# State-space stage: states reordered on TensorE and GpSimd, and a first unit with conv taps, softplus halves and first products on VectorE

**Profile.** The page is one execution under the profiler, slowest core; times in us unless marked ns, Lnnn a source line. Parts: engine busy times, 40 slices in busy tenths (PEclk is TensorE's granted clock), DMA queues, the critical chain, the costliest instruction groups (busy, mean ns, idle before and its releaser), DMA issues. The chain is left out here.

```text
span 2423.8 us, 35342 instructions
## 1 busy us (share of the span) xinstructions
PE 1896.8 (78%) x10252; PEld 1458.5 (60%) x10253; DVE 1647.2 (68%) x3017; ACT 1225.7 (51%) x2093; POOL 1329.1 (55%) x1018
## 2 busy tenths in 40 slices
PE   3797969797978787885699999907877785799970
PEld 1355545454545554554699999904655664799970
DVE  1498999989999999983644444437634897544438
ACT  1587878777787878781433333226632442211112
POOL 2487878797878787972233333335622420355532
PEclk9797989798898889886799999958987896799995
DMA  4154544454545454543311111142000014122226
GB/s 136 40 111 99 109 98 105 97 109 95 108 84 122 88 114 91 117 90 119 157 48 48 48 48 48 39 141 78 10 18 12 10 35 165 49 69 71 69 69 189
DMA packets 110234, 203.10 MB, mean 84 GB/s; under 512 B 12337, under 2 KB 49841, under 8 KB 109314
## 3 DMA queue, kind: packets, MB, share of 16 engines
q0 software_dynamic: 47088, 101.74, 20.4%
q1 hardware_dynamic: 62994, 99.67, 12.6%
HBM read 104.86 MB, written 32.01 MB: 56 GB/s over the span
## 5 line engine op out<-in xcount | busy, mean ns | idle before, releaser
L406 POOL TENSOR_TENSOR a_hs<-a_u,a_b_bc 128x1024 f32<-128x1024 f32 (+1 forms) x276 | 655.3, 2568 | 67.5 <-DVE a_delta L717 62.9
L806 DVE TENSOR_TENSOR_SCAN a_hs<-a_dA,a_carry,a_hs 128x512 f32<-128x512 f32 x512 | 627.6, 1265 | 36.3 <-ACT a_dA L570 25.5
L947 PE MATMUL a_h_ps<-k_ident,a_hs 128*128 128x128 f32 x2064 | 326.0, 304 | 160.3 <-DVE a_acc L769 91.9
L947 PEld LDWEIGHTS a_h_ps<-k_ident,a_hs 128*128 128x128 f32 x2064 | 265.4, 156 | 285.6 <-DVE a_hs L806 82.2
L570 ACT ACTIVATE a_dA<-a_delta,a_a_neg 128x512 f32<-128x512 f32 x512 | 347.4, 685 | 35.6 <-DVE a_hs L806 35.3
L585 ACT ACTIVATE a_part<-a_h_ps,a_c_tok 128x512 f32<-128x512 f32 x242 | 165.2, 683 | 126.5 <-PE a_h_ps L947 125.8
L416 POOL DMA_DIRECT2D a_acc<-a_part x121 | 148.0, 1223 | 111.5 <-ACT a_part L585 57.8
L1259 POOL DMA_INDIRECT expert_rows<-m0e_ys,k_pair x71 | 79.0, 1113 | 231.4 <-DVE m0e_ys L1315 220.5
L881 PE MATMUL a_fx<-a_hT,a_w_x 128*128 128x512 f32 x432 | 202.3, 600 | 2.2 <-ACT a_halo L502 1.4
L769 DVE SCALAR_TENSOR_TENSOR a_acc<-a_h_ps,a_c_tok,a_acc 128x512 f32<-128x512 f32 x242 | 176.6, 730 | 26.7 <-PE a_h_ps L947 26.6
L1278 ACT ACTIVATE m0e_gs<-m0e_g 128x512 f32<-128x512 f32 x71 | 42.4, 597 | 269.9 <-PE m0e_u L1356 269.9
(11 more groups left out here) (433 smaller groups left out, 3731.6 us busy)
## 6 DMA issues: line engine op xcount, KB each, us to landing
a_acc<-a_part POOLq DMA_DIRECT2D x123, 512.0 KB, 5.5
a_b_bc<-b_rows SPq DMA_DIRECT2D x132, 256.0 KB, 3.4
c_y<-expert_rows SPq DMA_DIRECT2D x16, 512.0 KB, 5.6
q_y<-expert_rows SPq DMA_DIRECT2D x16, 512.0 KB, 6.0
norm_rows<-a_x SPq DMA_DIRECT2D x9, 512.0 KB, 3.3
m0w_up<-in_m_up SPq DMA_DIRECT2D x1, 4096.0 KB, 12.4
m0w_gate<-in_m_gate SPq DMA_DIRECT2D x1, 4096.0 KB, 21.7
m0w_down<-in_m_down SPq DMA_DIRECT2D x1, 4096.0 KB, 31.7
```

Source lines behind the costliest of these rows:

```text
L406: last = pool.tensor_tensor(hs[k][:, w, :], u[s][:, w, :], b_bc[:, k:k + 1, :].broadcast_to([P, width, T]), ALU.mult)
L806: dve.tensor_tensor_scan(hs[k][:, c, :], dA[c][:], hs[k][:, c, :], carry[:, hf, c, n:n + 1], ALU.mult, ALU.add).then_inc(s_scan, 1)
L947: last = pe.transpose(hT_ps[j % 2][:, c * P:(c + 1) * P], hs[(n - 1) % NBUF][:, c, j * P:(j + 1) * P], ident[:])
```

**Starting point.**

| | us |
|---|---|
| time, median of 3 runs (2428.53 to 2434.28) | 2434.25 |
| profiled execution, own time | 2425.82 |
| span of its profile | 2423.8 |
| TensorE busy | 1896.8 (78%) |
| VectorE busy | 1647.2 (68%) |
| GpSimd busy | 1329.1 (55%) |
| ScalarE busy | 1225.7 (51%) |

**Task.**

```python
h = rmsnorm(layernorm(x), rms1_w)
xm, z = jnp.split(h @ W_in.T, 2, axis=-1)                 # 2 x 512 channels
xc = silu(causal depthwise conv, 4 taps, of xm + conv_b)
dt, Bm, Cm = jnp.split(xc @ W_xproj.T, [R, R + N], axis=-1)
delta = softplus(dt @ W_dt.T + b_dt)
dA  = exp(delta[..., None] * -exp(A_log))
dBx = delta[..., None] * Bm[:, :, None, :] * xc[..., None]
h_t = dA_t * h_(t-1) + dBx_t                              # scan over time
y   = einsum('ben,bn->be', h_t, C_t) + D_skip * xc
x   = x + (y * silu(z)) @ W_out.T                         # then router, experts, three more blocks
```

**Modification.** It has two parts. In the loop, TensorE's task o0 moves from behind the last turn of state 12 to between its last two turns; GpSimd's wait for the softplus subtraction moves from state 12 to state 13; the transfers of states 11 to 13 are issued after other instructions than before, with the two `front_u` products around the one of state 13; `front_power` moves from state 1 into state 0; and the product of state 15 is no longer cut into single tiles. For the first unit, `front_power` comes before GpSimd's two transfers; xc is projected once per channel group (two matrix products instead of eight), and VectorE applies the four taps from PSUM with weights conv_t, a new small load; ScalarE applies silu in place; softplus runs in halves; and VectorE instead of GpSimd makes the first half of u and of state 0's product. FRONT takes xc2 ahead of xc1, and TensorE waits for w_x only before the loop.

```diff
         LATE = {1: ["y0", "f0"], 2: ["y1", "xc0.0"], 3: ["y2", "xc0.2"], 4: ["y3"], 5: ["xc1.1", "xc1.2"], 6: ["xc2.0", "xc2.1"],
-                7: ["xc2.3", "xc3.0"], 8: ["xc3.2", "xc3.3"], 9: ["dt.0", "dt.1"], 10: ["d0", "d1"], 11: ["ct"], 12: ["o0", "o1"], 13: ["z1", "z2"],
+                7: ["xc2.3", "xc3.0"], 8: ["xc3.2", "xc3.3"], 9: ["dt.0", "dt.1"], 10: ["d0", "d1"], 11: ["ct"], 12: ["o1"], 13: ["z1", "z2"],
                 14: ["g0", "g1"]}
+        BETWEEN = {12: ["o0"]}
         MID_ACT = {1: ["norms"], 2: ["f1"], 10: ["dt"], 11: ["d2", "d3"], 13: ["z0"], 14: ["x1", "z2", "z3"]}
...
                    11: ["exp", "round", "ct"], 12: ["ln"], 13: ["z1"], 14: ["g0", "g1"], 15: ["rows"]}
-        LEAD, SHORT = 2, (15,)
+        LEAD, SHORT = 2, ()
         NEXT_ACT = {3: ["gates"]}
...
         ON_X = ("f0", "f1", "xc0", "xc1", "xc3", "d0", "d2", "ct", "o1", "z1", "z3", "g1")
-        FRONT = ["f0", "f1", "xc0", "xc1", "xc2", "xc3", "dt", "d0", "d1", "d2", "d3", "ct", "z0", "z1", "z2", "z3"]
+        FRONT = ["f0", "f1", "xc0", "xc2", "xc1", "xc3", "dt", "d0", "d1", "d2", "d3", "ct", "z0", "z1", "z2", "z3"]
...
-        SEQ = {b: [t for n in range(NS) for t in first_parts(EARLY.get(n, []) + LATE.get(n, []), b)] for b in "XY"}
+        SEQ = {b: [t for n in range(NS) for t in first_parts(EARLY.get(n, []) + BETWEEN.get(n, []) + LATE.get(n, []), b)] for b in "XY"}
         FSEQ = {b: [t for t in FRONT if side(t) == b] for b in "XY"}
...
         ROWS = R + 2 * NS
-        N_WEIGHTS = 16 * 11
+        N_WEIGHTS = 16 * 12
         N_PREP = 1 + EC + 7
...
             sp.dma_start(taps[:], io["conv_w"]).then_inc(s_wm, 16)
-            for t, n in ((rms1, "rms1"), (conv_b, "conv_b"), (w_proj, "w_proj0"), (w_dt, "w_dt"), (b_dt, "b_dt"),
+            for t, n in ((rms1, "rms1"), (conv_b, "conv_b"), (conv_t, "conv_t"), (w_proj, "w_proj0"), (w_dt, "w_dt"), (b_dt, "b_dt"),
                          (a_log, "a_log"), (d_skip, "d_skip"), (w_out, "w_out"), (per.rms2, "rms2"), (w_router, "w_router0")):
...
             pool.sem_inc(s_prep, 1)
-            for k in range(2):
-                pool.dma_start(acc[1][:, OFF[0]:TJ:2, :], part[:, k], accum_op=ALU.add).then_inc(s_add, 16)
-                pool.wait_ge(s_add, 16 * (k + 1))
...
             front_power(F0, 0)
+            for k in range(2):
+                pool.dma_start(acc[1][:, OFF[0]:TJ:2, :], part[:, k], accum_op=ALU.add).then_inc(s_add, 16)
+                pool.wait_ge(s_add, 16 * (k + 1))
             pool.wait_ge(s_xc, 1)
-            for q in range(2):
-                front_u(F0, 0, q)
-                if q == 0:
-                    pool.wait_ge(s_bl[0], 16)
-                pool.wait_ge(s_u, q + 1)
-                product(F0, 0, q, 0)
+            pool.wait_ge(s_first_u, 2)
+            pool.sem_inc(s_u, 1)
+            pool.sem_inc(s_dbx, 1)
+            front_u(F0, 0, 1)
+            pool.wait_ge(s_bl[0], 16)
+            pool.wait_ge(s_u, 2)
+            product(F0, 0, 1, 0)
             for n in range(1, LEAD):
...
                     for n in range(NS):
-                        if n == 1:
-                            front_power(F, 1 - hf)
                         ahead = n + LEAD
...
                         pool.wait_ge(s_bl[ahead % NBUF], loaded(U, ahead))
-                        if n == 12:
+                        if n == 13:
                             pool.wait_ge(s_sub, lin(F, 2, 2))
-                        for q in range(2):
-                            product(U, ahead, q, hf if ahead < NS else 1 - hf)
-                            if q == (1 if n else 0):
-                                add(U, n, hf if n else 1 - hf)
+                        s_of = hf if ahead < NS else 1 - hf
+                        product(U, ahead, 0, s_of)
+                        if n == 0:
+                            add(U, 0, 1 - hf)
+                            front_power(F, 1 - hf)
+                        product(U, ahead, 1, s_of)
+                        if n in (12, 13):
+                            add(U, n - 1, hf)
+                        elif n not in (0, 11):
+                            add(U, n, hf)
+                        if n == 13:
+                            pool.wait_ge(s_xc, lin(F, 1, 1))
+                            pool.wait_ge(s_free[side("xc3")], count("xc3", U))
+                            front_u(F, 1 - hf, 0)
+                            add(U, n, hf)
+                            front_u(F, 1 - hf, 1)
                         if n == 14:
                             rms(tile0, lambda per_: lin(U, per_, per_))
-                        if n == NS - 3:
-                            pool.wait_ge(s_xc, lin(F, 1, 1))
-                            pool.wait_ge(s_free[side("xc3")], count("xc3", U))
-                            for q in range(2):
-                                front_u(F, 1 - hf, q)
             end = (0, 2 * NB, None)
...
+            def first_taps_silu(name):
+                k = int(name[-1])
+                act.wait_ge(s_free[side(name)], count(name, None))
+                act.activation(xc[0][:, k, :], xc[0][:, k, :], ACT.Silu, bias=conv_b[:, k:k + 1]).then_inc(s_silu, 1)
+            def first_exp_round(q):
+                half = slice(2 * q, 2 * q + 2)
+                act.wait_ge(s_sp, 2 * q + 2)
+                e = act.activation(u[0][:, half, :], u[0][:, half, :], ACT.Exp, scale=-1.0)
+                if q == 0:
+                    e.then_inc(s_first, 1)
+                    act.wait_ge(s_first, 1)
+                else:
+                    e.then_inc(s_sp, 1)
+                    act.wait_ge(s_sp, EC + 1)
+                r = act.activation(acc[0][:].rearrange("p a b -> p (a b)")[:, q * 2 * T:(q + 1) * 2 * T],
+                                   u[0][:].rearrange("p a b -> p (a b)")[:, q * 2 * T:(q + 1) * 2 * T], ACT.Copy, bias=1.0)
+                if q == 0:
+                    r.then_inc(s_first, 1)
+                else:
+                    r.then_inc(s_q, 1)
+            def first_ln(q):
+                half = slice(2 * q, 2 * q + 2)
+                act.wait_ge(s_fix, q + 1)
+                e = act.activation(u[0][:, half, :], u[0][:, half, :], ACT.Ln, bias=1.0)
+                if q == 0:
+                    e.then_inc(s_first, 1)
+                else:
+                    e.then_inc(s_ln, 1)
             def softplus_exp(F, s):
...
                         act.activation(diag_d[:, c, :], ident[:], ACT.Copy, scale=d_skip[:, c:c + 1]).then_inc(s_prep, 1)
+                if name == "d2":
+                    first_exp_round(0)
                 if name == "ct":
-                    softplus_exp(F0, 0)
-                    softplus_round(F0, 0)
+                    first_exp_round(1)
+                    for q in range(2):
+                        first_ln(q)
                 if name == "z0":
-                    softplus_ln(F0, 0)
                     for c in range(EC):
...
                         act.activation(dA[c][:], delta[0][:, c, :], ACT.Exp, scale=a_neg[:, c, 0:1]).then_inc(s_da, 1)
-                evac(name, None, F0, 0, silu=True)
+                if name[:2] == "xc":
+                    first_taps_silu(name)
+                else:
+                    evac(name, None, F0, 0)
                 if name == "xc3":
-                    for b in "XY":
-                        act.wait_ge(s_free[b], max(FSEQ[b].index(t) for t in ("xc2", "xc3") if t in FSEQ[b]) + 1)
+                    act.wait_ge(s_silu, EC)
                     act.sem_inc(s_xc, 1)
...
             dve.sem_inc(s_acc, ND)
-            softplus_fix(F0, 0)
-            softplus_sub(F0, 0)
-            softplus_add(F0, 0)
+            dve.wait_ge(s_w, N_WEIGHTS)
+            for name in ("xc0", "xc2", "xc1", "xc3"):
+                c = int(name[-1])
+                ps = fx if side(name) == "X" else fy
+                dve.wait_ge(s_full[side(name)], count(name, None))
+                link(dve.tensor_scalar(xc[0][:, c, :], ps[:], conv_t[:, c, KC - 1:KC], None, ALU.mult))
+                for back in range(1, KC):
+                    tap = KC - 1 - back
+                    last = dve.scalar_tensor_tensor(out=xc[0][:, c, back:], in0=ps[:, 0:T - back], scalar=conv_t[:, c, tap:tap + 1],
+                                                    in1=xc[0][:, c, back:], op0=ALU.mult, op1=ALU.add)
+                    if back < KC - 1:
+                        link(last)
+                last.then_inc(s_free[side(name)], 1)
+            for q in range(2):
+                if q == 0:
+                    dve.wait_ge(s_first, 2)
+                else:
+                    dve.wait_ge(s_q, 1)
+                dve.scalar_tensor_tensor(out=flat(acc[0], q), in0=flat(acc[0], q), scalar=-1.0, in1=flat(u[0], q),
+                                         op0=ALU.add, op1=ALU.subtract).then_inc(s_fix, 1)
+                dve.wait_ge(s_fix, q + 1)
```

(28 more changed lines are left out.)

**Predicted.** The prediction took the opening before the first scan and the loop of eight units, with VectorE busy nearly throughout, as what matters; gains of 21 us (opening) and 28 us (loop) gave 2386 us, range 2362 to 2412.

**Effect.** The edit saved 2.5% of the run time.

| | before | after |
|---|---|---|
| time, median (before 2428.53 to 2434.28, after 2370.24 to 2373.95; 4 runs each) | 2432.77 us | 2372.16 us |
| profiled execution, own time | 2425.82 us | 2370.69 us |
| its span | 2423.8 us | 2368.8 us |

The ratio is 0.9753, with a 95% interval of 0.9737 to 0.977: 60.6 us less. The two spans differ by 55.0 us, all of it in the state-space stage: its last logits start at 1138.3 us before and at 1082.5 us after, in both pages in the 19th slice.

A forecast was written before the change was run, and what follows sets the result against it.

The forecast's parts named there:

- GpSimd's power ahead of its two transfers: Opening: power before GpSimd's two accumulating transfers starts the first transposes near 20 us instead of 33.6 us, 14 us gained.
- The conv taps on VectorE: Opening: convolution with two TensorE products per channel group and four VectorE taps takes about 21 us, 11 us gained.
- The slow projections behind it: Opening: the projections behind the convolution also run at TensorE's low clock, so 4 us go back.
- Softplus in halves: Opening: first product 5 us earlier, but the first turned states wait for z3 on TensorE; counted as 0.
- the softplus addition beside a nearly idle GpSimd: Loop, state 12: with state 14's product ahead of GpSimd's wait, the addition meets a nearly idle GpSimd; 3 us gained.
- o0 between the turns: Loop, state 12: moving o0 between the turns removes the 2.4 us wait before its residual.
- the softplus correction held up by the early product: Loop: the early product overlaps the rounding correction on VectorE and may hold it up by 1.9 us.
- net of 3.5 us a unit: Loop: addition and o0 gains less the correction's possible delay, 3.5 us a unit, 28 us in eight units.

**Why the prediction was right, and where its steps were wrong.**

The kernel went from 2432.77 us to 2372.16 us. About half of the 60 us comes from the opening and about half from the loop: with the opening's part alone the kernel took 0.9866 of the time before, with both 0.9753. Two moves in GpSimd's queue are the main cause. In the opening its small power computation (`front_power`), on which the first norms hang, stands ahead of two transfers, for each of which GpSimd waits, and TensorE starts 17.9 us earlier. In the loop GpSimd makes the product of state 14 before it waits for the softplus subtraction; with GpSimd's loop order put back alone, the loop's whole gain is gone. The forecast was 2386 us, a gain of 48 us, in two parts of 21 us (opening) and 28 us (loop).

- **GpSimd's power ahead of its two transfers: 14 us forecast, 17.9 us measured.** The mechanism was right. TensorE started at 15.7 us instead of 33.6 us, and the last weight was the next gate, as forecast; mis-sized was its landing, taken as 8.5 us behind its issue at 10.0 us as in the trace of the kernel before; it landed 5.6 us behind its issue. GpSimd's first transfer was issued at 9.9 us before and at 12.0 us after; that this is the reason is not shown. This move alone, made in the kernel before, gave 0.993 of the time.
- **The conv taps on VectorE: 11 us forecast, 12.0 us measured.** The convolution fell from 32.7 us (38.0 to 70.7) to 20.7 us (20.2 to 40.8). The four taps of a group take 3.06 us on VectorE, and the product of the last group waits 4.0 us for the taps of another group in the same PSUM bank, as forecast. The forecast had TensorE at its low clock; in fact the clock changed on the way, and the products of the four groups took 3.75, 3.08, 1.99 and 3.53 us.
- **The slow projections behind it: 4 us forecast to go back.** The forecast had them at the low clock. They took 6.51 us instead of 3.64 us, 2.9 us lost. TensorE had been busy for 31.0 of 32.7 us ahead of them before and ran them at a granted clock of 1.00, the upper of its two levels (2.4 GHz); after, it was busy for 12.1 of 20.8 us, and the granted clock in the projections was 0.56, near the lower level (1.2 GHz). From the start of these projections to the first weighted state it is 34.6 us after and 32.6 us before, 2.1 us lost in all.
- **Softplus in halves: 0 forecast, and no gain seen.** The first scans came 32.3 us earlier and the first turned states 27.8 us, because TensorE turns a state only behind the opening's last projection (z3): VectorE's wait there grew from 1.8 to 6.3 us. No run has the halves alone. So the opening gave 17.9 + 12.0 - 2.1 = 27.8 us in this trace; in the other kernels with the same opening the first turned state was weighted between 72.8 and 77.0 us, in this one at 75.5 us.
- **Loop, the softplus addition beside a nearly idle GpSimd: 3 us a unit forecast from VectorE's side. The size was right, the reason only half.** The two additions of a unit took 4.7 to 6.2 us before and take 2.9 us. But freeing VectorE is not what pays by itself: when one more wait of GpSimd's kept the additions free (2.35 us) in the kernel before, it became 0.85% slower. The gain comes with GpSimd's time: it makes the product of state 14 before it waits for the subtraction, stands there for 4.1 us instead of 7.9 us, 30 us over eight units, and the product of state 15, beside which the additions had run, is done 9.4 us behind the start of the correction instead of 15.5 us. With that wait put back alone, the kernel after took 0.9996 of the time before; with GpSimd's whole order put back, 0.9871, all of the loop's gain. The wait put back alone costs more than the whole order together; the new order then issues the transfer of state 11 behind the delayed product, in one unit 9.4 us behind the start of the correction where it was 4.3 us ahead of it in the kernel before. No run separates that share.
- **Loop, o0 between the turns: 2.4 us a unit forecast, nothing measured.** This step failed. o0 is the half of the output projection that VectorE's residual of state 12 needs. The wait before the residual went away, but with o0 put back alone the kernel took 0.9768, within the interval of the 0.9753 of the change (0.9737 to 0.977). From the correction to the logits (states 12 to 15) a unit is 3 us shorter through it and from there to the next correction 3 us longer. The forecast counted a wait of VectorE's as time of the kernel without asking what came next. VectorE finished the additions earlier, but GpSimd, which makes the next unit's u from them, did not get on: its wait for the additions went from 21.3 us to 0.4 us over the loop, and its wait before the transfers that add up ScalarE's share grew from 84.0 us to 112.0 us (for the last transfer alone from 16.7 us to 56.6 us). Each unit it stands 2.1 to 3.8 us for a transfer between the two u products of state 13, and up to 5.7 us once more behind the logits. In one unit compared, the next unit's first product even began 1.0 us later behind the correction than with o0 back. VectorE then waited longer for ScalarE's dA in the first states of a unit (31.9 us instead of 10.0 us over the loop). With transfers of half size, ScalarE's second share left out, the rest of the unit fell by 4.3 us, and the kernel to 0.963.
- **Loop, the softplus correction held up by the early product: 1.9 us a unit forecast to be lost, 0 measured.** It took 2.36 us for both halves before and after. The forecast had the early product run beside the correction. As the transfer of state 11 is now issued behind it, the product followed that of state 13 at once and ended 0.6 us ahead of the correction.

The forecast's net of 3.5 us a unit agrees with the 27.9 us that the loop is shorter in the traces, 3.5 us for each of eight units, because two of its errors, +2.4 and -1.9 us, nearly cancel. That agreement is luck. The opening gave 7 us more than the forecast's 21 us.

That an addition with both inputs in SBUF waits for GpSimd's product is what the Trainium skill states in "SBUF — State Buffer", section "Who interferes with whom": the pair of ports that the two engines share is locked for a whole instruction, and the other engine fully blocks. The traces agree for the additions: two of them took 2.35 us with GpSimd idle and up to 7.83 us beside its products. They do not for VectorE's scans, which also read two tiles from SBUF beside GpSimd's products: none of the 512 took more than 1.28 us, in either kernel. There the measurement decides.

Open is which part of the transfers sets the pace from the logits to the next correction, their chain one after the other or GpSimd's 1.3 us to issue each. Neither a kernel with less work for VectorE there was tried, nor the new place of GpSimd's wait with the old order of its transfers.

**What to carry to other kernels.**

When two engines wait for each other once a round, look at which of them has work that does not depend on the wait, and put that work before it: GpSimd's new order, with one product ahead of its wait, was worth 1.2% here, and that wait alone put back, with the transfers left in their new order, cost 2.4%. A wait that goes away on the busiest engine is a gain only if the next meeting point is ready earlier too; compare the rest of the round, not the state where the wait was. In an opening with nothing to overlap, look for work of no urgency that stands in the queue ahead of a tiny instruction on which the first chain hangs: here its move alone was worth 0.7%.

**What the runs showed of the hardware that was not expected.**

GpSimd's instructions that follow one another closely leave VectorE no place between them. In the kernel before, the two softplus additions start at 576.74 us and end at 582.37 us, and GpSimd's four single-tile products beside them are these:

```profile
574.74 5.41 POOL L406 TENSOR_TENSOR a_hs<-a_u,a_b_bc 128x512 f32<-128x512 f32 x4
```

They end at 580.15 us, and 2.2 us later, the time of two free additions, the additions end: both had waited for all four. To cut the product into single tiles had not let VectorE in. Scans of VectorE, also with two inputs in SBUF, showed no such stretching: 1265 ns on average and 1248 to 1284 ns in both kernels. GpSimd's undivided products took between 2.34 and 3.33 us in the kernel after; what lengthens them was not tested.

A transfer of 256 KB instead of 512 KB took GpSimd 0.97 us to issue instead of 1.30 us, and landed after 3.7 us instead of 5.5 us.
